# Channel sums of squares: float32 matmuls replaced by two bf16 parts, the low part made on GpSimd

**Profile.** One profiled execution on the slowest core, in us unless ns is written; L12 is line 12 of the kernel. 1 busy time (PEld: TensorE's weight loads), 2 busy tenths in 40 slices (PEclk: granted clock), 3 DMA queues, 4 the chain that ended last, 5 costly groups with the idle time before them and its releaser, 6 DMA issues.

```text
span 3225.8 us, 195904 instructions
## 1 busy us (share of the span) xinstructions
PE 3123.7 (97%) x85120; PEld 2599.5 (81%) x85120; DVE 2870.6 (89%) x4882; ACT 2282.8 (71%) x4705; POOL 2267.8 (70%) x2522
## 2 busy tenths in 40 slices
PE   4999999999999999999999999999999999999997
PEld 3788888888888888888888888888888888888885
DVE  5899999999999999999999999999999999999983
ACT  2577777777777777777777777777777777777764
POOL 4577777777777777777777777777777777767763
PEclk8999999999999999999999999999999999999995
DMA  3333333333333333333333333333333333333320
GB/s 85 85 92 88 95 90 88 95 88 88 94 90 89 94 90 89 94 92 88 89 95 89 89 99 86 89 98 86 91 96 88 88 97 87 88 94 81 78 68 24
DMA packets 385888, 283.33 MB, mean 88 GB/s; under 512 B 261931, under 2 KB 384908, under 8 KB 385036
## 3 DMA queue, kind: packets, MB, share of 16 engines
q1 hardware_dynamic: 384652, 270.69, 34.2%
q10 hardware_dynamic: 384, 0.11, 0.0%
HBM read 39.35 MB, written 38.54 MB: 24 GB/s over the span
## 4 chain that ended last, share of the span: by engine, by line
PE 93%; ACT 3%; issue 2%; DVE 1%; ACTq 0%; SPq 0%; POOL 0%; DMA 0%; POOLq 0%; DVEq 0%
PE pP L472 23%; PE pO L488 16%; PE pS L460 12%; PE pM L556 6%; PE pM L573 5%; PE pM L511 5%; PE pM L442 5%; PE pM L562 5%; PE pM L394 3%; PE pM L501 3%; PE pM L400 3%; PE pM L401 3%; PE pM L402 3%; PE pM L582 2%; PE pM L529 1%
## 5 line engine op out<-in xcount | busy, mean ns | idle before, releaser
L1051 POOL TENSOR_TENSOR T<-T,MX 128x588 f32<-128x588 f32 x1024 | 1212.5, 1186 | 871.5 <-DVE MX L828 871.1
L663 ACT ACTIVATE P<-pP 128x588 f32<-128x588 f32 x1024 | 673.7, 658 | 413.0 <-PE pP L472 406.7
L821 DVE TENSOR_TENSOR T<-pS,table 128x588 f32<-128x588 f32 x1024 | 783.7, 765 | 85.4 <-PE pS L460 67.3
L472 PE MATMUL pP<-K,T 113*128 113x113 f32 x6144 | 820.0, 270 | 2.1 <-ACT P L663 1.0
L828 DVE TENSOR_REDUCE MX<-T 128x12 f32<-128x588 f32 x1024 | 778.3, 760 | 26.0
L472 PEld LDWEIGHTS pP<-K,T 113*128 113x128 f32 x6144 | 603.1, 141 | 95.4 <-issue 2.7
L488 PEld LDWEIGHTS pO<-V,P 128*17 128x17 f32 (+1 forms) x49152 | 505.6, 103 | 179.0 <-ACT P L663 69.2
L488 PE MATMUL pO<-V,P 128*32 128x18 f32 (+1 forms) x49152 | 610.5, 184 | 13.5 <-issue 12.5
L460 PE MATMUL pS<-KE,QS 128*64 128x196 bf16 (+1 forms) x8192 | 478.0, 234 | 19.9 <-DMA KE<-KS 14.3
L768 ACT ACTIVATE rd<-pM,tiny 112x384 f32<-112x384 f32 x224 | 130.2, 581 | 352.2 <-PE pM L562 352.1
L460 PEld LDWEIGHTS pS<-KE,QS 128*64 128x64 bf16 x8192 | 292.9, 109 | 53.2 <-DMA KE<-KS 14.5
(11 more groups left out here) (94 smaller groups left out, 5963.5 us busy)
## 6 DMA issues: line engine op xcount, KB each, us to landing
KE<-KS SPq DMA_DIRECT2D x512, 147.0 KB
KS<-knh SPq DMA_DIRECT2D x768, 49.0 KB
QS<-qnh SPq DMA_DIRECT2D x768, 49.0 KB
out<-tok_out SPq DMA_DIRECT2D x384, 84.0 KB
tok_in<-x SPq DMA_DIRECT2D x224, 84.0 KB
KS<-knl SPq DMA_DIRECT2D x384, 49.0 KB
QS<-qnl SPq DMA_DIRECT2D x384, 49.0 KB
tok_in<-x SPq DMA_DIRECT2D x224, 63.0 KB
```

The costliest lines, as they stand in the source:

```text
L472: mm = pe.transpose(pP[:, c, QN * at:QN * at + QN], T[j % 4][0:QN, 2 * h:2 * h + 2, :], pick)
L663: act.activation(P32[j % 3][:, :, :].rearrange("p (c a w) q -> p c a (w q)", c=2, w=2), src, ACT.Exp).then_inc(p_made, 1)
L821: dve.tensor_tensor(T[j % 4][:, :, 0:L].rearrange("p (b h) k -> p b h k", b=2), pS[:, :, 0:HALF].rearrange("p b (h k) -> p b h k", k=L), t ...
L1051: pool.tensor_tensor(t, t, MX[j % 4][:, :].unsqueeze(2).broadcast_to([128, HEADS, L]), ALU.subtract).then_inc(shifted, 1)
```

**Starting point.**

| | before |
|---|---|
| time, median of 3 runs (lowest to highest) | 3227.89 us (3223.95 to 3230.11) |
| the profiled execution: its own time, and its span in the profile | 3227.62 us, 3225.8 us |
| mean granted TensorE clock of the profiled execution | 0.986 |
| TensorE matmuls busy | 3123.7 us, 97% of the span |
| VectorE busy | 2870.6 us, 89% |
| ScalarE busy | 2282.8 us, 71% |
| GpSimd busy | 2267.8 us, 70% |
| chain that ended last, shares of the span | PE 93%, ACT 3%, issue 2%, DVE 1% |
| of it the band matmuls over SQ (L556), over ybox2 (L573) | 6%, 5% |

**Computes.**

```python
def _L1_conv_ref(x):                        # x is _gn(x1), windows (1, 5, 20)
    w0, w1, w2 = WINDOW
    s = box_sum(box_sum(x, 1, w0), 2, w1)   # 5 neighbours along a row
    num = box_sum(s * s, 3, w2)             # 20 neighbouring channels
    d = box_sum(box_sum(box_sum(x * x, 1, w0), 2, w1), 3, w2)
    norm = c0[:, None] * c1[None, :]
    return jnp.nan_to_num(num / (d * norm[None, :, :, None]), nan=FILL)

x = x + _L0_conv_ref(_gn(x), qkv_w, qkv_b, proj_w, proj_b, rel_table)
x = x + _L1_conv_ref(_gn(x))
```

**Patch.** The two channel sums are computed with bf16 operands. Each float32 square is split into a high part and a low part. The high part is the upper 16 bits of the float32 value, read in place as bf16 with a stride of two; the low part is the difference between the value and that, which GpSimd writes as bf16 in a new operation per sum and group. TensorE multiplies both parts with a bf16 copy of the band and adds them in PSUM: per tile two bf16 matmuls of 96 columns with 128 weight columns, where there was one float32 matmul with 112. The tiles are 16 elements longer for that, and are filled with zeros at the start together with the new ones. ScalarE squares ybox two slots earlier (48 instead of 50) and writes SQ one slot earlier (46 instead of 47); the low parts are made in the slots 47 (SQ) and 48 (ybox2), three slots ahead of the matmuls in the slots 50 and 51. TensorE waits for the low parts, and once for the bf16 band. The diff:

```diff
@@ -48,8 +48,8 @@
 STAGE_AT = -13
 
 QK_AHEAD, X_AHEAD = (1 - QK_AT) // 4, (2 - FILL_AT) // 4
-Y_AT, PAIR_AT, FOUR_AT, BOX_AT, BOX_SQ_AT = 44, 44, 45, 46, 50
-SQ_AT, DEEP_AT, WIDE_AT, RATIO_AT, OUT_AT, STORE_AT = 47, 50, 51, 52, 53, 54
+Y_AT, PAIR_AT, FOUR_AT, BOX_AT, BOX_SQ_AT, LOW_BOX_AT = 44, 44, 45, 46, 48, 48
+SQ_AT, LOW_SQ_AT, DEEP_AT, WIDE_AT, RATIO_AT, OUT_AT, STORE_AT = 46, 47, 50, 51, 52, 53, 54
 
 NORM1 = dict(aggr=-21, mean=-20, dev=-20, var=-19, root=-19, scale=-18, weights=-16, high=-16, fold=-15)
 NORM2 = dict(aggr=39, mean=40, dev=40, var=41, root=41, scale=42)
@@ -182,8 +182,14 @@
         y2 = sb("y2", [C, 2 * TILES, PW])
         y4 = sb("y4", [C, 2 * TILES, SIDE])
         ybox = sb("ybox", [C, GTOK])
-        ybox2 = sb("ybox2", [C, GTOK])
-        SQ = sb("SQ", [C, GTOK])
+        ybox2 = sb("ybox2", [C, GTOK + 16])
+        SQ = sb("SQ", [C, GTOK + 16])
+
+        ybox2_low = sb("ybox2_low", [C, GTOK + 16], BF16)
+        SQ_low = sb("SQ_low", [C, GTOK + 16], BF16)
+        ybox2_high, SQ_high = (t[:, :].bitcast(BF16).rearrange("c (t half) -> c t half", half=2)[:, :, 1]
+                               for t in (ybox2, SQ))
+        band16 = sb("band16", [C, C], BF16)
         csq = sb("csq", [ROWS2, TILES * C])
         rd = sb("rd", [ROWS2, TILES * C])
         numt = sb("numt", [ROWS2, TILES * C])
@@ -251,6 +257,8 @@
         PE_LINKS, ACT_LINKS = (3, 2), (14, 11)
         folded = signal("folded")
         sq_made = signal("sq_made")
+        sq_low_made = signal("sq_low_made")
+        ybox2_low_made = signal("ybox2_low_made")
         y_made = signal("y_made")
         ybox_step = signal("ybox_step")
         ybox2_made = signal("ybox2_made")
@@ -545,7 +553,9 @@
 
             def deep_squares(G):
                 k = STEPS * (G // GROUPS) // 4 + G % GROUPS + DEEP_AT // 4
-                pe.wait_ge(sq_made, G + 1)
+                if G == 0:
+                    pe.wait_ge(dve_setup, 8)
+                pe.wait_ge(sq_low_made, G + 1)
                 if k + QK_AHEAD < ALL_UNITS:
                     pe.wait_ge(ql_made, k + QK_AHEAD + 1)
                 elif k - 2 < ALL_UNITS:
@@ -553,8 +563,10 @@
                 else:
                     pe.wait_ge(ratio_made, G)
                 for t in range(TILES):
-                    mm = pe.matmul(bankB[0:ROWS2, C * t:C * t + C], SQ[:, ROWS2 * t:ROWS2 * t + ROWS2], band,
-                                   start=True, stop=True)
+                    at = ROWS2 * t
+                    pe.matmul(bankB[:, C * t:C * t + C], SQ_high[:, at:at + 128], band16[:, :], start=True, stop=False)
+                    mm = pe.matmul(bankB[:, C * t:C * t + C], SQ_low[:, at:at + 128], band16[:, :],
+                                   start=False, stop=True)
                 mm.then_inc(csq_made, 1)
 
             def wide_squares(G):
@@ -564,14 +576,17 @@
 
             def deep_y(G):
                 k = STEPS * (G // GROUPS) // 4 + G % GROUPS + DEEP_AT // 4
-                pe.wait_ge(ybox2_made, G + 1)
+                pe.wait_ge(ybox2_low_made, G + 1)
                 if k + QK_AHEAD < ALL_UNITS:
                     pe.wait_ge(kl_made, k + QK_AHEAD + 1)
                 else:
                     pe.wait_ge(out_made, G)
                 for t in range(TILES):
-                    mm = pe.matmul(bankC[0:ROWS2, C * t:C * t + C], ybox2[:, ROWS2 * t:ROWS2 * t + ROWS2], band,
-                                   start=True, stop=True)
+                    at = ROWS2 * t
+                    pe.matmul(bankC[:, C * t:C * t + C], ybox2_high[:, at:at + 128], band16[:, :],
+                              start=True, stop=False)
+                    mm = pe.matmul(bankC[:, C * t:C * t + C], ybox2_low[:, at:at + 128], band16[:, :],
+                                   start=False, stop=True)
                 mm.then_inc(num_made, 1)
 
             def turn_x1(G):
@@ -744,14 +759,14 @@
                 m, v = divmod(G, GROUPS)
                 if G:
                     act.wait_ge(csq_made, G)
-                act.activation(SQ[:, :], X1[m % 2][:, GTOK * v:GTOK * v + GTOK], ACT.Square,
+                act.activation(SQ[:, 0:GTOK], X1[m % 2][:, GTOK * v:GTOK * v + GTOK], ACT.Square,
                                bias=g[1][:, NB:NB + 1], scale=g[1][:, RS:RS + 1]).then_inc(sq_made, 1)
 
             def square_box(G):
                 act.wait_ge(ybox_step, 3 * G + 3)
                 if G:
                     act.wait_ge(num_made, G)
-                act.activation(ybox2[:, :], ybox[:, :], ACT.Square).then_inc(ybox2_made, 1)
+                act.activation(ybox2[:, 0:GTOK], ybox[:, :], ACT.Square).then_inc(ybox2_made, 1)
 
             def keep_squares(G):
                 act.wait_ge(csq_made, G + 1)
@@ -928,11 +943,11 @@
             def make_tables():
 
                 dve.wait_ge(bias_in, 16 * L)
-                setup_link(8, dve.tensor_copy(table[0][:, :].rearrange("p (h k) -> p h k", h=HEADS),
+                setup_link(9, dve.tensor_copy(table[0][:, :].rearrange("p (h k) -> p h k", h=HEADS),
                                               bias_raw[:, :, :].rearrange("p k h -> p h k")))
                 for i, t in enumerate((3, 2, 1, 0)):
                     mask = K[:, K_MASK + L * t:K_MASK + L * t + L].unsqueeze(1).broadcast_to([128, HEADS, L])
-                    setup_link(9 + i, dve.tensor_tensor(
+                    setup_link(10 + i, dve.tensor_tensor(
                         table[t][:, :].rearrange("p (h k) -> p h k", h=HEADS),
                         table[0][:, :].rearrange("p (h k) -> p h k", h=HEADS), mask, ALU.add))
 
@@ -954,6 +969,7 @@
                     half_of.unsqueeze(1).broadcast_to([128, UNITS * HP, 2])))
 
             setup_link(7, dve.tensor_copy(DG[C:C + 1, :], K[C:C + 1, K_ID:K_ID + C + 1]))
+            setup_link(8, dve.tensor_copy(band16[:, :], band))
 
             for s in range(FIRST_SLOT, END_SLOT + 1):
                 if s == -2:
@@ -1028,6 +1044,20 @@
                 pool.tensor_tensor(ybox[:, :].rearrange("c (r w) -> c r w", w=SIDE), y4[:, :, :],
                                    Y[:, :, 4:SIDE + 4], ALU.add).then_inc(ybox_step, 1)
 
+            def low_squares(G):
+                pool.wait_ge(sq_made, G + 1)
+                if G:
+                    pool.wait_ge(csq_made, G)
+                pool.tensor_tensor(SQ_low[:, 0:GTOK], SQ[:, 0:GTOK], SQ_high[:, 0:GTOK], ALU.subtract
+                                   ).then_inc(sq_low_made, 1)
+
+            def low_box(G):
+                pool.wait_ge(ybox2_made, G + 1)
+                if G:
+                    pool.wait_ge(num_made, G)
+                pool.tensor_tensor(ybox2_low[:, 0:GTOK], ybox2[:, 0:GTOK], ybox2_high[:, 0:GTOK], ALU.subtract
+                                   ).then_inc(ybox2_low_made, 1)
+
             def wrap(U):
 
                 m, u = divmod(U, UNITS)
@@ -1051,7 +1081,8 @@
                 pool.tensor_tensor(t, t, MX[j % 4][:, :].unsqueeze(2).broadcast_to([128, HEADS, L]),
                                    ALU.subtract).then_inc(shifted, 1)
 
-            zero = [*tok_in, P32[0], XL, V[0], V[1], T[0], T[1], T[2], T[3], O[0], O[1], Y]
+            zero = [*tok_in, P32[0], XL, V[0], V[1], T[0], T[1], T[2], T[3], O[0], O[1], Y,
+                    SQ, ybox2, SQ_low, ybox2_low]
             one = [XH, OT]
             for t in zero:
                 pool.memset(t[tuple([slice(None)] * len(t.shape))], 0.0).then_inc(pool_fills, 1)
@@ -1068,6 +1099,10 @@
                         wrap(U)
                 for j in steps(s + 1):
                     shift(j)
+                for G in groups(s, LOW_SQ_AT):
+                    low_squares(G)
+                for G in groups(s, LOW_BOX_AT):
+                    low_box(G)
                 for U in units(s, X1_STATS_AT + 1):
                     if U % UNITS < UNITS - 1:
                         wrap(U)
```

**Effect.** New time over old: 0.969, so faster.

| | before | after |
|---|---|---|
| time, median of 4 runs (lowest to highest) | 3226.72 us (3223.95 to 3230.11) | 3130.21 us (3119.91 to 3137.57) |
| ratio to before, 95% interval | | 0.969 (0.9671 to 0.9709) |
| the profiled execution's own time, and its span | 3227.62 us, 3225.8 us | 3126.64 us, 3124.8 us |

A forecast was written before the change was run, and what follows sets the result against it. TensorE was taken to bound the kernel: 0.70 us less work a unit, less 0.2 us of waits, gave 0.5 us, or 112 us over 224 groups, from 3228 to 3116 us. Predicted: 3115 us, range 3065 to 3165 us.

The forecast's parts named there:

- The bound: Chain of waits of one unit with a group: all pieces are TensorE's, and the unit lasts 12.14 us.
- The length of a bf16 matmul: Two channel sums: 41 to 60 ns per 96-column matmul, likeliest 52, instead of 96 ns; 0.70 us saved a unit.
- GpSimd's cost: Two new subtractions of 448 elements on GpSimd: 1.06 us each, raising its load from 9.12 to 11.24 us a unit.
- The waits: TensorE, VectorE and GpSimd, at 11.2 to 11.45 us a unit, wait for each other: 0.2 us a unit.
- VectorE limit: VectorE is busy for 11.28 us of a unit with a group, so not all of TensorE's saving is left free.
- The moved squares: Box square and low parts made earlier: no work removed, and GpSimd's result gets three slots to arrive.

**Why the prediction was right, and where it missed.**

The forecast was 3115 us, 3065 to 3165 us; measured were 3130 us, 3.1% less than before. The main cause is the one it named: TensorE bounded the kernel, and the two channel sums take less of it. With eight bf16 matmuls in place of eight float32 passes each of the two sums of a group went from 0.77 to 0.35 us. From TensorE's starts this is 6.05 us per image of 97.15, or 194 us in 32 images. Half of it became time, 97 us; most of the other half is a wait of TensorE for ScalarE.

Point by point:

- **The bound, right.** The chain of a unit with a group was all TensorE's for 12.14 us, and without the saved work it shortened to 11.56 us.
- **The length of a bf16 matmul, mis-sized.** The forecast took 52 ns from a range of 41 to 60 ns, as weights of 128 columns read with a stride might not load behind 96 streaming columns. Measured were 43 ns, close to the 41 ns forecast for the streaming alone, so the saving was 0.84 to 0.86 us a group and not 0.70. The stride cost nothing: the load of a high part and of a packed low part both have 99 ns in the profile. Of other matmuls of the same kernel, a 97 x 96 bf16 load has 123 ns, so the wider bf16 load is the shorter one, and a 113 x 128 float32 load has 141 ns. The Trainium skill, "TensorE: Matmul & The Clock Gate", section "Weight-path perf modes — Fast Weight Load (FWL) and DoubleRow", says that fast weight load is on when there are 128 weight columns that aren't float32, packed or strided; these rows agree with that, though no run here took one of the two conditions away from the channel sums.
- **GpSimd's cost, mis-sized a little.** 1.06 us was forecast for each subtraction of 448 elements, from a similar one of 392 elements with a bf16 input; measured were 0.93 us. An addition of 448 elements that stands in the profile of the kernel before, at 932 ns, would have given that.
- **The waits, mis-sized and wrong in cause.** The forecast gave 0.2 us a unit, 45 us in all, to three engines (TensorE, VectorE, GpSimd) that stand close to their limits. About 0.26 us came back in a plain unit with a group, and 97 us in all, 0.43 us a group. In the kernel as it is most of that is a wait for ScalarE: from the sum of the denominators over a logarithm, an exponential and OT, the copy of the turned attention output, of 0.5 to 0.6 us each, to the projection to V. From starts, the stretch before that projection takes 2.29 us more an image, 73 us in 32 images. The faster sum over ybox2 lies between the start of that path and its end, so it took 0.42 us away from what TensorE had to do meanwhile. GpSimd has no part: with its two subtractions left out, 387 us of its work, while TensorE still multiplied the low tiles, the ratio to the kernel before was 0.9722 against 0.969. Nor does a lighter VectorE help by itself: with its statistics over a quarter of the tokens the ratio was 0.9684. Nor does it help to copy OT first: with TensorE turning the attention output, and ScalarE copying it, ahead of the inversion, the kernel got slower, 0.9855, as the output projection then waited for VectorE's ratio behind the same inversion.
- **A second limit just under the first.** With the sum of the denominators issued 0.73 us earlier, so that the wait for OT was gone from units with a group, the ratio was 0.9629; with the lighter VectorE as well it was 0.9571 and the units stood at 11.33 us, close to TensorE's own 11.29 us. The forecast's VectorE limit was therefore real, but it lay just behind ScalarE's path and not in front of it.
- **The moved squares, missed.** The forecast counted them as free, as they add no work. Alone, with the float32 matmuls kept, they made the kernel 0.47% slower, 15 us: once per image the square of SQ, now in slot 46, stands on ScalarE ahead of OT, in the one unit of eight that has no group but carries the normalisation links, and that unit went from 10.96 to 11.57 us. In the kernel after it has 11.55 us. But putting the square back doesn't return the time there: in the changed kernel with the earlier sum, SQ's square back in slot 47 gave 0.9643 against 0.9629. The stretch from the scores to the projection to V fell from 1.36 to 0.86 us, and the matmul with the next image's weights, which waits for ScalarE's copies of V behind that square, came 0.52 us later.

The errors are of opposite sign. Forecast were 157 us saved (224 x 0.70) and 45 us of them lost to waits; measured were 194 us saved and 97 us lost. They leave a forecast 15 us too low. That the sum came out so near is partly luck; what was sound is that the saving was taken from the chain and cut by what the other engines leave free. Some 0.7 us per image of the returned time lies elsewhere, 0.30 in the series of matmuls to V and 0.40 spread over other stretches; no run was spent on it, and its cause stays open.

**What to carry to other kernels.**

When the bounding engine is made faster, look for each path that leaves it and comes back to it, and compare the path's length with the work that the engine has meanwhile: a saving inside such a loop counts only up to its slack (here 0.42 us were taken out, and about 0.26 us came back), a saving outside counts in full until the next engine is full. The list order of an engine that is 72% busy can still set the end, and putting one operation first moves the wait to the other path; starting both paths earlier removed it here, until VectorE was the next limit. An operation moved to another slot without new work has a price wherever something on the chain stands behind it, and its old place can have one as well once other work has become shorter.

**What the runs showed of the hardware.**

- A bf16 matmul of 96 columns with new weights of 96 x 128 every time runs every 43 ns at a granted clock of 1.00; a float32 pass of 96 columns with 96 x 112 weights needs 96 ns. The two sums of a group together cost 16 x 43 ns where they cost 16 x 96 ns.
- bf16 weights read in place from the upper halves of float32 values, every second bf16 element, load in the 99 ns of packed ones. The Trainium skill, "SBUF — State Buffer", section "Specifications (TRN2)", says that full bandwidth needs at least two hits in each 16-byte line; a step of 4 bytes fits that, and no larger step was tried here.
- A wait of TensorE ahead of short matmuls is longer than the chain shows. The records of the 48 matmuls to V last 184 ns each and start 13 ns apart; with a wait ahead of them the chain has 0.06 us of waiting and 0.81 us of matmuls in place of 0.63 us, 0.24 us more, and by starts TensorE stood still for 0.23 us more.
